# Folding a layernorm into the query projection and copying the attended rows out of PSUM once

## The chip, the cores and the metric

The kernel runs on one core of one Trainium2 chip. The metric is device time in microseconds (us), from one launch to the end of its last instruction. Times before are the median of three runs; the rows come from one profiled execution.

## What is computed

A cross-attention block and a mixture-of-experts feed forward, all in fp32, for 32 batch items of 100 rows and width 512. In short form:

```
def xattn(xn, ctx):                    # xn = layernorm(x), per row
    q, k, v = xn @ WQ.T, ctx @ WK.T, ctx @ WV.T      # 16 heads of 32
    s = einsum('bhqd,bhkd->bhqk', q, k) / sqrt(32)
    s = where(causal, s, -inf)         # so only the first 100 context rows count
    y = einsum('bhqk,bhkd->bhqd', softmax(s), v)
    return merge_heads(y) @ Wfc.T + bfc
x = x + xattn(layernorm(x), ctx)
x = x + ffn(layernorm(x))              # 16 experts by top-k, and one shared expert
```

The layernorm has no learned scale: `(x - mean) / sqrt(var + 1e-5)`. So `xn @ WQ.T` equals `rstd * (x @ (WQ - rowmean(WQ)).T)`, with `rstd` one number per row of x.

## The kernel before, in words

Every fp32 product is made of three products of rounded halves (`product`, lines 80 to 82): high by high, high by low, low by high. So each operand exists twice: ScalarE copies the whole tile to the rounded type (`hi`, the helper `copy` on line 389), and another engine subtracts that from the whole (`lo`, the helper `low_part` on line 87). Which engine does the subtraction is written out by hand, as is the order of all work on every engine.

`attention` runs over 8 groups (g) of 4 batch items, with one step per item (n = 4g + b, b from 0 to 3) and three steps more at the end. `groups` writes out the first group and the last two; the five between run in a loop on the device (`Fori`). The steps are a software pipeline. In step n, TensorE makes the scores of item n (`psA <- kbd, qT`), turns the probabilities of item n-1 through the identity (`psB <- ident, probs`, L792), projects the attended rows of item n-2 (`psD <- wo, yT`), turns the second layernorm of item n-3 (`psC <- ident, xn`, L749), multiplies probabilities and values of item n-1 (`psA <- pT, v`) and makes the values of item n+1 (`psD <- wv, cT`). I call a step with b = 0, 1 or 2 plain. In a step with b = 3, the group-end step, the next group's keys (`psB <- cT, wk`) and queries (`psB <- xT, wq`) are made as well, in chunks 0 to 3 and 4 to 7, and between them the four items' rows x, normalised as `xn`, are turned (`turn(xn, xt_full)`, L749) and split into `xT.hi` and `xT.lo`.

Around the attended rows: the product of probabilities and values leaves head j of each chunk in a strip of 32 partitions of PSUM. ScalarE copies the four strips into `yT.hi` (128x400), VectorE subtracts the four from PSUM into `yT.lo` (`attended`), and the projection of the next step, and the next scores that overwrite `psA`, wait for that (`y_lo`). ScalarE's order in a plain step is: copies of the turned probabilities (`p_hi`), second layernorm, `exponentials` of heads 0 to 3, split of x2, the four strips, exponentials of heads 4 to 7, values, the other eight heads. VectorE inverts the sums per half (`invert`), and GpSimd's step is:

```
if has(n - 2):  ... xr = xres + bias                     # the residual's bias
if has(n):      normalise(n, b, 0)                       # heads 0 to 7
if has(n - 2):  rstd(mv2 ...); offset2 ...               # second layernorm, four small instructions
if has(n):      normalise(n, b, 1)                       # heads 8 to 15
```

SP issues the loads: the key placement for the next item (eight transfers), one x per step, and the transposed context of a whole group (`craw`), which is loaded a group ahead.

Of the kernel before, what the change touches and what calls it, by code (L numbers as in the profile page):

```python
# [21 lines left out]
P = 128  # L22
# [79 lines left out]
def attention(nc, t, logits, handover):  # L102
    ctx = ExitStack()
    with ctx:
# [3 lines left out]
        def sem(name):  # L108
# [4 lines left out]
        xin = sb("xin", [SQ, GB, D])  # L113
        xn = sb("xn", [SQ, D])
        xT = Halves(ctx, nc, "xT", [P, KC, GT])
        craw = handover.craw
        cT = Halves(ctx, nc, "cT", [P, KC, GT])
# [6 lines left out]
        yT = Halves(ctx, nc, "yT", [P, KC, SQ])  # L124
        xres = sb("xres", [SQ, D])
# [7 lines left out]
        mask = sb("mask_sb", [SQ, SQ])  # L133
        bias = sb("bias_sb", [SQ, D])
        stats1 = sb("stats1", [SQ, 2, 6])
        stats2 = sb("stats2", [SQ, 2, 6])
        mv1 = sb("mv1", [SQ, 2, 2])
        mv2 = sb("mv2", [SQ, 2, 2])
        offset2 = sb("offset2", [SQ, 2, 1])
        half = sb("half", [SQ, 1])  # L140
# [7 lines left out]
        WS = 2 * len("kqvo")  # L148
        WB = 3
        assert WB * 2 * D <= 2 * NH * SQ  # L150
        consts_in = sem("consts_in")
        gate_in = sem("gate_in")
# [7 lines left out]
        ln1_stats, ln1_mv, ln1_eps, ln1_rstd, xn_done = (sem(s) for s in  # L160
            ("ln1_stats", "ln1_mv", "ln1_eps", "ln1_rstd", "xn_done"))
        xt_full, xT_hi, xT_lo = sem("xt_full"), sem("xT_hi_s"), sem("xT_lo_s")
# [7 lines left out]
        PV_full, y_hi, y_lo = sem("PV_full"), sem("y_hi"), sem("y_lo")  # L170
# [64 lines left out]
        def _(sp):  # L235
# [7 lines left out]
            def load_x(m, slot):  # L243
                sp.dma_start(xin[:, slot, :], t.x[ds(m * SQ, SQ), :]).then_inc(x_in[slot], 16)

            def load_w(j):
                src = t.w["kqvo"[j // 2]].rearrange("(k p) n -> p k n", p=P)
                sp.dma_start(stage(j), part(src, j)).then_inc(w_in[j % WB], 16)
# [11 lines left out]
            load_x(0, 0)  # L260
# [3 lines left out]
            for m in range(1, GB):  # L264
                load_x(m, m)
            for j in range(2, WS):
# [8 lines left out]
            sp.wait_ge(ctx_lo, GB)  # L275
            load_ctx(1)

            def step(g, b):
# [6 lines left out]
                if has(n + 4):  # L285
                    ge(sp, xn_done, n + 1)
                    load_x(n + 4, b)
                if has(n - 2):
# [32 lines left out]
        def _(pool):  # L321
# [5 lines left out]

            def rstd(mv, slot, stat, eps_done, done, count):
# [5 lines left out]
                pool.tensor_tensor(var, var, half[:, :], ALU.pow).then_inc(done, 1)  # L334
# [6 lines left out]
            rstd(mv1, 0, ln1_mv, ln1_eps, ln1_rstd, 1)  # L341
            pool.memset(kbd.hi[:, :, :].bitcast(f32), 0.0).then_inc(setup, 1)
            pool.memset(kbd.lo[:, :, :].bitcast(f32), 0.0).then_inc(setup, 1)
            for b in range(GB):
                if b < 2:
                    ctx_split(b, b)
                if b + 1 < GB:
                    rstd(mv1, (b + 1) % 2, ln1_mv, ln1_eps, ln1_rstd, b + 2)
# [7 lines left out]

            def step(g, b):
                n = g * GB + b
                if has_next(g, b):
                    for i in (0, 1):  # L360
                        ctx_split(n + 1 + i, i)
                    rstd(mv1, 0, ln1_mv, ln1_eps, ln1_rstd, n + 2)
# [6 lines left out]
                if has_next(g, b):  # L369
                    for i in range(1, GB):  # L370
                        rstd(mv1, i % 2, ln1_mv, ln1_eps, ln1_rstd, n + 2 + i)
                if has(n):
                    normalise(n, b, 0)
                if has(n - 2):
# [5 lines left out]
                                       ALU.mult).then_inc(ln2_offset, 1)  # L380
                if has(n):
# [1065 lines left out]
```

## Time and profile before

| | us |
|---|---|
| median of 3 runs | 1918.04 |
| lowest and highest | 1915.28, 1918.94 |
| the profiled execution | 1918.9 |
| its span in the trace | 1917.4 |
| busy: TensorE, VectorE, ScalarE, GpSimd | 1824.8, 1015.2, 892.5, 428.4 |

The span runs from the first recorded event to the last; what lies around it is 1.5 us. In the trace PE is TensorE's matmul queue, PEld its weight loads, DVE is VectorE, ACT is ScalarE, POOL is GpSimd and SP the queue that issues most transfers. `out<-in` are the program's names, L87 is line 87 of the kernel. A busy TensorE is not TensorE at its peak, since its matmuls overlap.

### The profile page before, as it was taken

How to read it: one execution, taken by the hardware profiler on the slowest of the kernel's cores; microseconds unless marked ns; L12 is line 12 of the kernel's file. 1: busy time of each engine (PE TensorE's matmuls, PEld its weight loads, DVE VectorE, ACT ScalarE, POOL GpSimd, SP SyncE). 2: the span in 40 equal slices, each digit the busy share in tenths (PEclk: the TensorE clock that was granted, in tenths of full speed). 3: DMA queues.
4: the chain of work that ended last, by engine and by line, in shares of the span. 5: the costliest groups of instructions: out<-in, count | busy, mean ns of one | idle time of the engine just before them, and what ended most of it. 6: DMA issues, size and time to landing. Idle time of an engine off the chain costs nothing.

```text
span 1917.4 us, 29006 instructions
## 1 busy us (share of the span) xinstructions
PE 1824.8 (95%) x9756; PEld 1636.5 (85%) x9756; DVE 1015.2 (53%) x1668; ACT 892.5 (47%) x2284; POOL 428.4 (22%) x520
## 2 busy tenths in 40 slices
PE   6799999999998799999999999999999999999996
PEld 5687787887886589999999999999999999999995
DVE  5778878778778434222223554544545554545441
ACT  3666867767768421111112444444444444444431
POOL 2324333334333201300001111221111221221110
PEclk9899999999999799999999999999999999999998
DMA  4233323324225512312232555555555555555521
GB/s 153 56 83 112 115 69 119 95 88 120 71 84 159 185 52 71 68 66 66 66 131 94 165 149 164 149 151 149 145 158 151 159 149 159 148 154 152 160 44 17
DMA packets 129998, 222.82 MB, mean 116 GB/s; under 512 B 47272, under 2 KB 66728, under 8 KB 129932
## 3 DMA queue, kind: packets, MB, share of 16 engines
q1 hardware_dynamic: 114156, 183.56, 31.2%
q0 software_dynamic: 15776, 38.40, 8.9%
q8 instruction: 39, 0.64, 0.1%
q14 instruction: 27, 0.22, 0.0%
HBM read 163.38 MB, written 45.40 MB: 109 GB/s over the span
## 4 chain that ended last, share of the span: by engine, by line
PE 64%; DVE 1%; ACT 1%; POOL 0%; issue 0%; ACTq 0%
PE psG L80 7%; PE psG L82 7%; PE psG L81 7%; PE psU L82 7%; PE psU L81 7%; PE psU L80 7%; PE psY L80 7%; PE psY L81 7%; PE psY L82 7%; PE psY L1189 1%; DVE h_lo L87 0%; DVE hg L1353 0%; POOL out L1126 0%; ACT h_hi L1227 0%; ACT hg L1251 0%
## 5 line engine op out<-in xcount | busy, mean ns | idle before, releaser
L1251 ACT ACTIVATE hg<-psG 128x384 f32<-128x384 f32 (+1 forms) x192 | 95.3, 496 | 615.5 <-PE psU L82 615.5
L1353 DVE TENSOR_TENSOR hg<-psU,hg 128x384 f32<-128x384 f32 (+1 forms) x192 | 108.1, 563 | 469.5 <-ACT hg L1251 469.5
L80 PE MATMUL psY<-dn_hi,h_hi 128*128 128x512 f32 x584 | 229.6, 393 | 2.1 <-DVE h_lo L87 2.1
L82 PE MATMUL psY<-dn_hi,h_lo 128*128 128x512 f32 x584 | 230.7, 395 | 0.0
L81 PE MATMUL psY<-dn_lo,h_hi 128*128 128x512 f32 x584 | 230.1, 394 | 0.0
L440 ACT ACTIVATE probs<-probs,peak 100x100 f32<-100x100 f32 x512 | 186.2, 368 | 9.8 <-DVE peak L636 9.2
L87 DVE TENSOR_TENSOR gu_lo<-gu_raw,gu_hi 128x1024 fp32r<-128x1024 f32 x135 | 165.6, 1227 | 45.0 <-ACT gu_hi L1227 45.0
L87 DVE TENSOR_TENSOR h_lo<-hg,h_hi 128x384 fp32r<-128x384 f32 (+1 forms) x192 | 108.3, 564 | 122.0 <-ACT h_hi L1227 122.0
L1112 POOL DMA_INDIRECT xg<-after_attention_normed,idx_gather x48 | 48.7, 1016 | 549.8 <-PE psY L1189 535.4
L354 POOL TENSOR_TENSOR probs<-probs,total 100x800 f32<-100x800 f32 x64 | 97.6, 1524 | 301.2 <-DVE total L641 300.3
L1227 ACT ACTIVATE h_hi<-hg 128x384 fp32r<-128x384 f32 (+1 forms) x192 | 101.7, 529 | 128.3 <-DVE hg L1353 128.3
L1227 ACT ACTIVATE gu_hi<-gu_raw 128x1024 fp32r<-128x1024 f32 x135 | 141.3, 1047 | 0.0
L80 PE MATMUL psG<-wk_then_tokens_hi,gu_hi 128*128 128x384 f32 (+1 forms) x384 | 133.0, 346 | 3.7 <-DVE gu_lo L87 3.7
L82 PE MATMUL psG<-wk_then_tokens_hi,gu_lo 128*128 128x384 f32 (+1 forms) x384 | 131.5, 343 | 0.0
L81 PE MATMUL psG<-wk_then_tokens_lo,gu_hi 128*128 128x384 f32 (+1 forms) x384 | 131.0, 341 | 0.0
L80 PE MATMUL psG<-xT_hi,gu_hi 128*128 128x384 f32 x384 | 130.7, 340 | 0.0
L80 PEld LDWEIGHTS psY<-dn_hi,h_hi 128*128 128x128 f32 x584 | 109.7, 188 | 23.9 <-issue 2.8
L80 PE MATMUL psU<-wk_then_tokens_hi,gu_hi 128*128 128x384 f32 (+1 forms) x384 | 130.0, 339 | 0.0
L81 PE MATMUL psU<-wk_then_tokens_lo,gu_hi 128*128 128x384 f32 (+1 forms) x384 | 130.0, 339 | 0.0
L82 PE MATMUL psU<-wk_then_tokens_hi,gu_lo 128*128 128x384 f32 (+1 forms) x384 | 130.0, 339 | 0.0
L82 PEld LDWEIGHTS psY<-dn_hi,h_lo 128*128 128x128 f32 x584 | 109.5, 187 | 23.6
L82 PE MATMUL psG<-xT_hi,gu_lo 128*128 128x384 f32 x384 | 129.4, 337 | 0.0
(166 smaller groups left out, 4502.6 us busy)
## 6 DMA issues: line engine op xcount, KB each, us to landing
gu_raw<-in_wgu SPq DMA_DIRECT2D x135, 512.0 KB, 4.1
dn_raw<-in_wdn SPq DMA_DIRECT2D x136, 256.0 KB, 3.2
xin<-in_x SPq DMA_DIRECT2D x32, 200.0 KB
craw<-in_ctxT SPq DMA_DIRECT2D x8, 800.0 KB, 6.4
kbd_hi<-kT_hi SPq DMA_DIRECT2D x128, 50.0 KB, 2.0
kbd_lo<-kT_lo SPq DMA_DIRECT2D x128, 50.0 KB, 2.0
xres<-in_x SPq DMA_DIRECT2D x32, 200.0 KB
after_attention<-x SPq DMA_DIRECT2D x32, 200.0 KB
```

The source lines that it names most:

```text
L80: nc.tensor.matmul(out, lhs.hi[li], rhs.hi[ri], start=first, stop=False)
L81: nc.tensor.matmul(out, lhs.hi[li], rhs.lo[ri], start=False, stop=False)
L82: return nc.tensor.matmul(out, lhs.lo[li], rhs.hi[ri], start=False, stop=last)
L87: return eng.tensor_tensor(lo, whole, hi.bitcast(f32), ALU.subtract)
L354: pool.tensor_tensor(scores, scores, total[:, b % 2, heads].unsqueeze(2).broadcast_to([SQ, HH, SQ]), ALU.mult).then_inc(normed, 1)
L440: last = nc.scalar.activation(scores, scores, ACT.Exp, bias=peak[:, b % 2, h:h + 1], scale=DK ** -0.5, accum_out=total[:, b % 2, h:h + 1])
L1112: pool.indirect_dma_start(xg[:, i, :], None, t.xn2, bass.IndirectOffsetOnAxis(ap=idx_gather[:, i:i + 1], axis=0))\
L1189: last = nc.tensor.transpose(X[:, k * P:(k + 1) * P], xg[:, i, k * P:(k + 1) * P], ident[:, :])
L1227: return nc.scalar.activation(out, in_, ACT.Copy)
L1251: nc.scalar.activation(hg[:, f % 2, 0:n], G[f % 2][:, 0:n], ACT.Gelu).then_inc(gelu_done, 1)
L1353: nc.vector.tensor_tensor(hg[:, f % 2, 0:n], U[f % 2][:, 0:n], hg[:, f % 2, 0:n], ALU.mult)\
```

## The change

1. The four turns of x per group, with their normalisation, go. x comes transposed from memory (`xT`), is split into halves by ScalarE and GpSimd in two pieces per group, and shares the buffer `craw` with the context. The mean is taken out of the query weights once, at the start: products with a tile of ones/512 give the mean over the input features, VectorE subtracts it, and the halves are made from the centred weights. The factor `rstd` goes into the mask instruction, which becomes one `scalar_tensor_tensor`: scores times `rstd`, plus mask. The statistics of x are still made by VectorE, an item per step.
2. ScalarE copies the four attended strips from PSUM into a plain fp32 tile `yf`, waits for its own copies, and copies `yf` to `yT.hi` in one instruction of 128x400. GpSimd subtracts `yT.hi` from `yf`, in its queue behind the first `normalise`. The next scores wait for `y_taken`, the four copies; the projection waits for `y_lo` as before.
3. All groups are written out; there is no device loop in `attention`.
4. The context of the next group is loaded in step b = 2, and the turned x of the group after next in step b = 3, into the same buffer.

```diff
 def groups(eng, step):
-    for b in range(GB):
-        step(0, b)
-    with eng.Fori(1, NG - 2) as g:
-        for b in range(GB):
-            step(g, b)
-    for g in (NG - 2, NG - 1):
+    for g in range(NG):
         for b in range(GB):
             step(g, b)
...
 @block.sync
-            load_x(0, 0)
             load_ctx(0)
             load_w(0)
             load_w(1)
+            sp.dma_start(xin[:, :, :], t.w["q"].rearrange("(k p) n -> p k n", p=P)).then_inc(wq_in, 16)
+            sp.wait_ge(ctx_lo, GB)
+            load_xraw(0)
+            load_w(2)
+            sp.wait_ge(wq_lo, 1)
+            for m in range(GB):
                 load_x(m, m)
-            for j in range(2, WS):
+            for j in range(3, WS):
...
             place_keys(0)
-            sp.wait_ge(ctx_lo, GB)
-            load_ctx(1)
+            sp.wait_ge(xT_lo, 2)
+            load_xraw(1)
...
+                if b == 2 and g < NG - 1:
+                    sp.wait_ge(xT_lo, 2 * g + 4)
+                    load_ctx(g + 1)
...
-                if b == 3 and not (isinstance(g, int) and g >= NG - 2):
+                if b == 3 and g < NG - 2:
                     sp.wait_ge(ctx_lo, n + 5)
-                    load_ctx(g + 2)
+                    load_xraw(g + 2)
 @block.gpsimd
+            def x_split(g, i):
+                pool.wait_ge(xT_hi, 2 * g + i + 1)
+                s = slice(2 * i * SQ, 2 * (i + 1) * SQ)
+                low_part(nc.gpsimd, xT.lo[:, :, s], xraw[:, :, s], xT.hi[:, :, s]).then_inc(xT_lo, 1)
+            def attended(n):
+                pool.wait_ge(y_hi, n)
+                low_part(nc.gpsimd, yT.lo[:, :, :], yf[:, :, :], yT.hi[:, :, :]).then_inc(y_lo, 1)
             def step(g, b):
+                if b in (0, 1) and g < NG - 1:
+                    x_split(g + 1, b)
                 if has_next(g, b):
                     for i in (0, 1):
                         ctx_split(n + 1 + i, i)
-                    rstd(mv1, 0, ln1_mv, ln1_eps, ln1_rstd, n + 2)
...
                 if has(n):
                     normalise(n, b, 0)
+                if has(n - 1):
+                    attended(n)
                 if has(n - 2):
                     rstd(mv2, b % 2, ln2_mv, ln2_eps, ln2_rstd, n - 1)
...
+                if has_next(g, b):
+                    rstd1(g + 1)
                 if has(n):
                     normalise(n, b, 1)
 @block.scalar
-            for j in range(3):
+            for j in range(2):
                 w_split(j)
-            for b in range(GB):
-                kq_hi(b, b + 1)
-                xT_split(b, b)
-                if b < 3:
-                    w_split(3 + b)
-            for j in (6, 7):
+            kq_hi(0, 1)
+            act.wait_ge(wq_centred, 1)
+            copy(w["q"].hi[:, :, :], xin[:, :, :]).then_inc(wq_hi, 1)
+            kq_hi(1, 2)
+            for i in range(2):
+                x_split(0, i)
+            w_split(2)
+            kq_hi(2, 3)
+            w_split(3)
+            kq_hi(3, 4)
+            for j in (4, 5):
                 w_split(j)
...
+                if b in (0, 1) and g < NG - 1:
+                    x_split(g + 1, b)
...
                     for j in range(HC):
                         q = slice(DK * j, DK * (j + 1))
-                        copy(yT.hi[q, :, :], A[q, :, j * SQ:(j + 1) * SQ]).then_inc(y_hi, 1)
+                        last = copy(yf[q, :, :], A[q, :, j * SQ:(j + 1) * SQ])
+                    last.then_inc(y_taken, 1)
+                    act.wait_ge(y_taken, n)
+                    copy(yT.hi[:, :, :], yf[:, :, :]).then_inc(y_hi, 1)
 @block.vector
+            kq_lo(0, 1)
+            dve.wait_ge(wq_mean, 1)
+            nc.vector.tensor_tensor(xin[:, :, :], xin[:, :, :], A[:, 0, :].unsqueeze(1).broadcast_to([P, KC, D]),
+                                    ALU.subtract).then_inc(wq_centred, 1)
+            kq_lo(1, 2)
+            dve.wait_ge(wq_hi, 1)
+            low_part(nc.vector, w["q"].lo[:, :, :], xin[:, :, :], w["q"].hi[:, :, :]).then_inc(wq_lo, 1)
...
-                nc.vector.tensor_tensor(
-                    scores.rearrange("p (c j) k -> p c j k", j=HC),
-                    A[0:SQ, chunks, 0:HC * SQ].rearrange("p c (j k) -> p c j k", j=HC),
-                    mask[:, :].unsqueeze(1).unsqueeze(1).broadcast_to([SQ, KC // 2, HC, SQ]),
-                    ALU.add).then_inc(masked, 1)
+                nc.vector.scalar_tensor_tensor(
+                    scores.rearrange("p (c j) k -> p c (j k)", j=HC),
+                    A[0:SQ, chunks, 0:HC * SQ],
+                    mv1[:, n % (2 * GB), 1:2],
+                    mask[:, :].unsqueeze(1).broadcast_to([SQ, KC // 2, HC * SQ]),
+                    ALU.mult, ALU.add).then_inc(masked, 1)
...
-            def attended(n):
-                for j in range(HC):
-                    dve.wait_ge(y_hi, HC * (n - 1) + j + 1)
-                    q = slice(DK * j, DK * (j + 1))
-                    last = low_part(nc.vector, yT.lo[q, :, :], A[q, :, j * SQ:(j + 1) * SQ], yT.hi[q, :, :])
-                last.then_inc(y_lo, 1)
...
+                if has(n + 4):
+                    ln1(n + 4)
                 if has(n + 1):
                     v_split(b + 1, n + 1)
 @block.tensor
-            for b in range(GB):
+            kq(0, 1)
+            pe.wait_ge(wq_in, 16)
+            for k in range(KC):
+                last = nc.tensor.matmul(A[:, 0, :], ones, xin[:, k, :], start=k == 0, stop=k == KC - 1)
+            last.then_inc(wq_mean, 1)
+            for b in range(1, GB):
                 kq(b, b + 1)
-                pe.wait_ge(xn_done, b + 1)
-                ge(pe, xT_lo, b)
-                turn(xn, xt_full)
-            pe.wait_ge(xT_lo, GB)
-            pe.wait_ge(w_lo, 4)
+            pe.wait_ge(xT_lo, 2)
+            pe.wait_ge(wq_lo, 1)
...
-                    ge(pe, y_lo, n - 1)
+                    ge(pe, y_taken, n - 1)
...
-                    x_turn(g, n + 1, 0)
...
-                    x_turn(g, n + 2, 1)
                     kq(2, uses_kq(g, 2))
-                    x_turn(g, n + 3, 2)
                     kq(3, uses_kq(g, 3))
...
-                    x_turn(g, n + 4, 3)
```

## Rows read from the trace of the kernel before

**Rows 1.** The profile's page, part 1: busy us by engine (share), x instructions.
```profile
PE 1824.8 (95%) x9756; PEld 1636.5 (85%) x9756; DVE 1015.2 (53%) x1668; ACT 892.5 (47%) x2284; POOL 428.4 (22%) x520
```

**Rows 2.** Windows by stage: stretch, length, busy us (instructions) by engine, clock, DMA.
```profile
0.00:45.54 45.54, 27.67 (x124) 25.79 (x125) 24.54 (x34) 16.84 (x25) 12.10 (x19) 0.93 0.51 162
...
119.91:492.72 372.81, 351.99 (x2002) 292.89 (x2000) 298.99 (x550) 265.70 (x950) 138.41 (x190) 1.00 0.34 99
492.72:566.90 74.18, 70.45 (x402) 58.65 (x400) 59.37 (x110) 53.10 (x190) 27.69 (x38) 1.00 0.31 89
...
655.47:1917.40 1261.93, 1243.88 (x6556) 1154.25 (x6556) 525.73 (x778) 456.06 (x753) 198.86 (x205) 0.99 0.43 124
```

**Rows 3.** TensorE's waits, 60 to 700 us: releaser, total us, times, longest.
```profile
PE psB L792 <- POOL probs L354: 19.4, 25, 5.3
...
PE psA L80 <- DVE yT_lo L87: 5.9, 22, 0.3
```

**Rows 4.** Timeline, one plain step: start, us, engine, line, operation [idle <- releaser].
```profile
514.39 0.40 PE L80 MATMUL psD<-wv_hi,cT_hi 128*100 128x512 f32 x1
...
514.59 2.06 ACT L389 ACTIVATE yT_hi<-psA 32x400 fp32r<-32x400 f32 x4 [0.18 <-PE psA L82]
...
515.12 2.32 DVE L87 TENSOR_TENSOR yT_lo<-psA,yT_hi 32x400 fp32r<-32x400 f32 x4
...
518.25 0.60 ACT L389 ACTIVATE v_hi<-psD 100x512 fp32r<-100x512 f32 x1
...
518.57 0.19 DVE L641 RECIPROCAL total<-total 100x8 f32<-100x8 f32 x1
...
518.84 1.52 POOL L354 TENSOR_TENSOR probs<-probs,total 100x800 f32<-100x800 f32 x1 [6.82 <-DVE total L641]
...
520.42 0.89 PE L792 MATMUL psB<-ident,probs 100*100 100x100 f32 x8 [0.43 <-POOL probs L354]
520.45 0.21 POOL L332 TENSOR_SCALAR mv<-mv 100x1 f32<-100x1 f32 x1
...
521.09 0.46 PE L80 MATMUL psD<-wo_hi,yT_hi 128*100 128x512 f32 x1
...
522.05 1.53 POOL L354 TENSOR_TENSOR probs<-probs,total 100x800 f32<-100x800 f32 x1
...
523.92 0.85 PE L792 MATMUL psB<-ident,probs 100*100 100x100 f32 x8
...
527.16 0.40 PE L80 MATMUL psD<-wv_hi,cT_hi 128*100 128x512 f32 x1
```

**Rows 5.** Timeline of the written-out group-end step, from its context split on.
```profile
536.46 2.39 POOL L87 TENSOR_TENSOR cT_lo<-craw,cT_hi 128x400 fp32r<-128x400 f32 x2
...
539.91 0.42 PE L80 MATMUL psB<-cT_hi,wk_then_tokens_hi 128*128 128x400 f32 x1 [0.84 <-DVE pT_lo L87]
...
547.54 0.56 PE L749 MATMUL psC<-ident,xn 100*128 100x100 f32 x4 [0.34 <-DVE xn L561]
...
550.93 0.56 PE L749 MATMUL psC<-ident,xn 100*128 100x100 f32 x4 [0.45 <-DVE xn L561]
```

**Rows 6.** Prices: one timeline row, then groups by line (busy us, mean ns).
```profile
14.07 1.03 POOL L87 TENSOR_TENSOR cT_lo<-craw,cT_hi 128x400 fp32r<-128x400 f32 x1
...
L624 DVE TENSOR_TENSOR probs<-psA,mask_sb 100x800 f32<-100x800 f32 x64 | 62.8, 982 | 13.7 <-PE psB L792 6.9 <-PE psA L82 6.8
...
L87 POOL TENSOR_TENSOR cT_lo<-craw,cT_hi 128x400 fp32r<-128x400 f32 x16 | 22.1, 1402 | 0.0
...
L389 ACT ACTIVATE cT_hi<-craw 128x400 fp32r<-128x400 f32 x32 | 14.5, 524 | 4.1 <-DMA craw<-in_ctxT 4.1
```

**Rows 7.** Timeline: the first product of the kernel and the last projection.
```profile
15.16 0.70 PE L80 MATMUL psB<-cT_hi,wk_then_tokens_hi 128*128 128x400 f32 x1 [15.16 <-POOL cT_lo L87]
...
635.20 0.75 PE L80 MATMUL psD<-wo_hi,yT_hi 128*100 128x512 f32 x1 [2.94 <-DVE yT_lo L87]
```

**Rows 8.** The profile's page, part 6: transfers, KB each, us from issue to landing.
```profile
craw<-in_ctxT SPq DMA_DIRECT2D x8, 800.0 KB, 6.4
```

More of the change, by code:

```diff
@@ L124, in attention @@
         yT = Halves(ctx, nc, "yT", [P, KC, SQ])
+        yf = sb("yf", [P, KC, SQ])
         xres = sb("xres", [SQ, D])
@@ L132, in attention @@
         ident = sb("ident", [P, P])
-        mask = sb("mask_sb", [SQ, SQ])
+        mask = sb("mask_sb", [SQ, HC * SQ])
         bias = sb("bias_sb", [SQ, D])
-        stats1 = sb("stats1", [SQ, 2, 6])
+        stats1 = sb("stats1", [SQ, 6])
         stats2 = sb("stats2", [SQ, 2, 6])
-        mv1 = sb("mv1", [SQ, 2, 2])
+        mv1 = sb("mv1", [SQ, 2 * GB, 2])
         mv2 = sb("mv2", [SQ, 2, 2])
         offset2 = sb("offset2", [SQ, 2, 1])
-        half = sb("half", [SQ, 1])
+        half = sb("half", [SQ, GB])
+        ones = probs[:, 1, NH * SQ - P:NH * SQ]
         peak = sb("peak", [SQ, 2, NH])
@@ L146, in attention @@
         Dk = ctx.enter_context(nc.psum_tensor("psD", [P, 512], f32))
-        WS = 2 * len("kqvo")
+        WORDER = "kvo"
+        WS = 2 * len(WORDER)
         WB = 3
-        assert WB * 2 * D <= 2 * NH * SQ
+        assert WB * 2 * D <= 2 * NH * SQ - P
         consts_in = sem("consts_in")
+        wq_in, wq_mean, wq_centred, wq_hi, wq_lo = (sem(s) for s in
+            ("wq_in", "wq_mean", "wq_centred", "wq_hi_s", "wq_lo_s"))
+        xraw_in, ones_set = sem("xraw_in"), sem("ones_set")
         gate_in = sem("gate_in")
@@ L333, in rstd @@
                 pool.wait_ge(eps_done, count)
-                pool.tensor_tensor(var, var, half[:, :], ALU.pow).then_inc(done, 1)
+                pool.tensor_tensor(var, var, half[:, 0:1], ALU.pow).then_inc(done, 1)
             def ctx_split(m, b):
@@ L339, in ctx_split @@
                 low_part(nc.gpsimd, cT.lo[:, :, s], craw[:, :, s], cT.hi[:, :, s]).then_inc(ctx_lo, 1)
-            rstd(mv1, 0, ln1_mv, ln1_eps, ln1_rstd, 1)
             pool.memset(kbd.hi[:, :, :].bitcast(f32), 0.0).then_inc(setup, 1)
             pool.memset(kbd.lo[:, :, :].bitcast(f32), 0.0).then_inc(setup, 1)
-            for b in range(GB):
[L345 to L348, printed above, removed]
+            for b in range(2):
+                ctx_split(b, b)
+            for i in range(2):
+                x_split(0, i)
+            rstd1(0)
             def normalise(n, b, half):
@@ L392, in w_split, with x_split @@
                 act.wait_ge(w_in[j % WB], 16 * (j // WB + 1))
-                copy(part(w["kqvo"[j // 2]].hi, j), stage(j)).then_inc(w_hi, 1)
-            def xT_split(m, b):
-                act.wait_ge(xt_full, m + 1)
-                copy(xT.hi[:, :, b * SQ:(b + 1) * SQ], C[:, 0:KC * SQ].rearrange("p (k n) -> p k n", k=KC))\
-                    .then_inc(xT_hi, 1)
+                copy(part(w[WORDER[j // 2]].hi, j), stage(j)).then_inc(w_hi, 1)
+            def x_split(g, i):
+                if i == 0:
+                    act.wait_ge(xraw_in, 16 * (g + 1))
+                s = slice(2 * i * SQ, 2 * (i + 1) * SQ)
+                copy(xT.hi[:, :, s], xraw[:, :, s]).then_inc(xT_hi, 1)
             def ctx_split(m, b, g):
@@ L604, in _ @@
                 kq_lo(i, i + 1)
+                ln1(i - KC)
             v_split(0, 0)
@@ L718, in step @@
                     x2T_split(b, n)
-                if nxt:
-                    xT_split(n + 4, 3)
-                if has(n - 1):
-                    attended(n)
                 if nxt:
@@ L799, in x2_turn @@
                 if b == 3:
-                    if has(n + 4):
-                        pe.wait_ge(xT_lo, n + 5)
-                    else:
-                        pe.wait_ge(lg_done, g)
+                    ge(pe, x2T_lo, n - 3)
+                    pe.wait_ge(lg_done, g)
                 else:
@@ L1426 @@
         "wdn": np.ascontiguousarray(wdn),
-        "mask": np.where(np.tril(np.ones((SQ, SQ), bool)), 0.0, NEG).astype(np.float32),
+        "mask": np.tile(np.where(np.tril(np.ones((SQ, SQ), bool)), 0.0, NEG).astype(np.float32), (1, HC)),
         "row_base": ((np.arange(TT)[None, :] * (P // E) + np.arange(P)[:, None] // E) * SQ).astype(np.float32),
```

113 lines of the change are left out of this document (41 added, 72 removed).

## The prediction, made before the changed kernel was run

> **What bounds the kernel now.** The share of busy time comes first [rows 1]: TensorE is busy 95% of the span, so at first sight any of its work that goes is time gained. The windows by stage [rows 2] qualify that. The feed forward, 1262 of 1917 us, keeps TensorE at 99% and is not touched. All of the change lies in the first 655 us, where TensorE has gaps: in the five groups that run in the loop it is busy 352.0 of 372.8 us. The same windows give the periods: (492.72 - 119.91) / 5 = 74.56 us for a group inside the loop and 74.18 us for the group that is written out behind it. The list of TensorE's waits [rows 3] says what the gaps are: most of all the normalised probabilities from GpSimd (19.4 us), then the low part of the attended rows from VectorE (5.9 us).
>
> The timeline of one plain step [rows 4] shows how they come about. I count from the first value product at 514.39 to the next at 527.16: 12.77 us. ScalarE copies the four head strips (514.59 to 516.65), then takes the exponentials of heads 4 to 7, and at 518.25 goes on to the values. VectorE subtracts the four strips (515.12 to 517.44), then makes the second peaks, and only then inverts the sums at 518.57. GpSimd normalises from 518.84 to 520.36, and TensorE's turn of the probabilities, ready for 0.43 us, starts at 520.42. The output projection follows at 521.09 with no wait. Its input, the low part of the attended rows, has been there since 517.44. So each plain step hangs on one chain: attended copies, exponentials, reciprocal, normalise, turn. The low part has 3.65 us of slack beside it.
>
> **The change, part by part.**
>
> *The attended rows (plain step).* ScalarE's four copies keep their price, and a fifth, of 128x400, comes behind them and a wait on ScalarE's own copies. A 128x400 copy takes 0.52 us [rows 6]. No row shows ScalarE waiting on itself; GpSimd goes from one instruction to the next in 0.09 us, 520.36 to 520.45 [rows 4], so I take 0.6 us for both. VectorE loses the four subtractions, so the second peaks no longer hold the reciprocal back; it follows the exponentials. These end at about 518.22 + 0.6 = 518.82, the reciprocal at 519.14, normalise runs 519.22 to 520.74, and the turn starts at 520.80, 0.38 us later than now. The subtraction now stands in GpSimd's queue behind that normalise. GpSimd's price for a 128x400 subtraction is 1.03 us alone and 1.40 us in the mean [rows 6]; the lower bound is half of a normalise of 800, 0.76 us. I take 1.03. It ends at 521.86 and the projection starts at 521.92, 0.83 us late. Behind it wait four small instructions for the second layernorm and the second normalise, now 520.45 to 522.05 and 522.05 to 523.58. They become 521.89 to 523.49 and 523.49 to 525.02. The second turn, now at 523.92, starts at 525.07, later than the projection ends (524.75). From there all is as now: **the plain step grows by 1.15 us**, to 13.9. With 0.76 us it grows by 0.88, with 1.40 by 1.52.
>
> The mean of 1.40 us comes from group-end steps, where VectorE subtracts two SBUF tiles at the same time; there two GpSimd pieces take 2.39 us [rows 5]. In the plain step VectorE then runs bn_stats, the value subtraction and the mask, of which the last two read PSUM. The Trainium skill ("SBUF — State Buffer", Who interferes with whom) says that a VectorE instruction with at most one SBUF input doesn't contend with GpSimd; by that rule 1.03 holds and 1.40 doesn't. The Trainium skill's "GPSIMD Engine Reference" (3.1) gives about 2.6 cycles per element for two inputs; my estimate from it at 1.2 GHz is 0.87 us, which would take 0.16 us off each step, 3.7 us off the sum; its advice there, to leave elementwise work to VectorE, speaks against this move.
>
> How many steps pay: those that project behind a plain step, items 2 to 31 without the seven group starts, 23. The group starts don't, since the long group-end step gives GpSimd time. 23 x 1.15 = **+26.4 us**. Scores now need only the four copies, which frees TensorE's short wait of about 0.24 us a step, 5.9 us in all [rows 3]; it gains nothing while the turn behind them waits for normalise.
>
> *The folded layernorm.* Four turns of xn go from each of seven group-end steps. In the written-out one [rows 5] the second starts at 547.54 and the third at 550.93; with the idle time ahead and up to the next product the four cost 0.35, 0.97, 0.95 and 0.28, together 2.55 us: 7 x 2.55 = **-17.9 us**. With them go VectorE's and ScalarE's instructions on them, which aren't on the path. The key projection at 539.91 waits for VectorE's turned probabilities, behind the context split; that split waits for the port behind GpSimd's normalise, which is 1.15 us late, so I let the delay pass on (counted above).
>
> *What is added for it.* The split of x, two pieces per group in steps 0 and 1, costs ScalarE twice 0.5 us and GpSimd twice 1.03 per piece [rows 6]. GpSimd's comes ahead of the bias, so the residual and then the value products may come up to 2.06 us late. The turn that follows the scores waits 0.43 us for normalise now [rows 4], and 0.43 + 0.38 + 0.24 = 1.05 us once normalise is later and the scores earlier; GpSimd's idle 6.82 us takes up more, so I count it as hidden. At worst 1.0 us in 14 steps would show, 14 us. ScalarE's piece delays the turned probabilities by 0.9 us, which the late second turn covers. The statistics, one bn_stats and one bn_aggr per item, move into VectorE's time freed by the attended rows (2.3 us). The mask with its scale has the same 800 elements from PSUM; I price it as now, 0.98 us [rows 6]. An upper bound of twice that would put about 1 us on each plain step.
>
> *Queues.* The context for the next group is issued in step 2, one step ahead in place of a whole group, behind the key placement and the x load; it lands in 6.4 us [rows 8] and is wanted a step later: hidden. The same buffer takes the turned x in step 3, which is the longest of the four.
>
> *Written-out groups.* Five groups leave the loop: 5 x (74.56 - 74.18) = **-1.9 us** [rows 2]. The written-out group has more code to fetch and is no slower for it.
>
> *Opening and end.* The first product waits until 15.16 for GpSimd's part of the context [rows 7], behind the first layernorm; that can come at about 12. But the query weights now pass four mean products (some 2 us by the 0.46 us of a 512-column product [rows 4]), centring, copy and low part one after another, 2048 elements per partition each (about 2.5, 2.3 and 2.5 us by the 800-element mask and the 400-element copy [rows 6]); the x loads and the last weights queue behind on SP, and ScalarE's key copies behind those weights. I take **+2 us** for the first scores (45.54 now [rows 2]), with -3 (only the early start) and +5 (if the last weights land late besides) as bounds. At the end the last projection waits for the low part already (2.94 us [rows 7]): 0.6 more copy and 1.03 for 0.57 us, with 0.3 us one step before: **+1.3 us**.
>
> *Sum.* 26.4 - 17.9 - 1.9 + 2 + 1.3 = +9.9 us. The profiled execution took 1918.9 us, 1.5 more than its span and 0.9 above the median of the three runs, 1918.0. On the median that is **1928 us**, +0.5%.
>
> **The rivals.**
>
> *The subtraction pays the contended price* (1.40 us): 23 x 0.37 = 8.5 us more, 1936. For it: the mean [rows 6]. Against: GpSimd's bias and normalise keep their times beside the same VectorE work.
>
> *The group-end step swallows its share.* If the key projection starts right behind the router, because VectorE has no statistics and less of a queue ahead of the context split, seven of the 23 delays vanish: 8 us less, 1920, no change to be measured. Against: GpSimd's own two pieces, 536.46 to 538.85 [rows 5], are needed as well, and they follow its normalise.
>
> *Faster: the low part arrives in time.* GpSimd is idle 6.82 us before the first normalise [rows 4]; a subtraction there would be done before 519. If it doesn't stand behind normalise in effect, the plain steps stay near 12.8 us, the 26.4 us fall away and the turns' gain stays: about 1902. It decides at 521.09: ready before, and TensorE sees no new wait. Against: the code puts it behind normalise, and a queue runs in order.
>
> **How the numbers follow.** As worked out 0.52, contended 0.18, swallowed 0.18, in time 0.12. A change under 0.2% (3.8 us) can't be told from none here. Slower takes the first two, less a little for a sum that comes out small: 0.68; same 0.19; faster 0.13. The range is 1914 to 1940: it leaves out the last rival, and covers 0.88 to 1.52 us per step and the opening's bounds.
>
> **What would show it.** In the changed profile the plain step should be 13.9 us; TensorE's first projection product should wait for yT_lo from GpSimd, and its turns for probs, over 35 us together; the turns of xn should be gone and the group-end step about 1.4 us shorter; GpSimd's 128x400 subtraction should read 1.03 us. I am wrong if the projection shows no wait on GpSimd, if the mask costs over 1.2 us, or if the opening moves by more than 5 us.

## The result, and the profile after

The changed kernel takes 1925.59 us in the median (1922.91 to 1927.71, 8 runs), the kernel before 1917.76 us beside it (1915.14 to 1921.46, 8 runs): ratio 1.0044, 95% interval 1.0033 to 1.0055. It is 7.8 us slower. The forecast was 1928, slower. The sum came out; three of its terms did not, and the experiments say which.

The page after, part 1, busy time by engine (before: [rows 1]): VectorE lost 91 us, GpSimd gained 48, TensorE is as busy as before.

```profile
PE 1821.4 (95%) x9636; PEld 1627.3 (85%) x9636; DVE 923.8 (48%) x1477; ACT 905.8 (47%) x2299; POOL 476.6 (25%) x520
```

The windows by stage after (before: [rows 2]), from first scores to first scores: the opening, five groups, the seventh group, the feed forward.

```profile
0.00:50.20 50.20, 30.29 (x117) 25.93 (x117) 22.09 (x27) 15.96 (x22) 12.85 (x15) 0.90 0.52 165
122.81:494.74 371.93, 348.43 (x1921) 286.58 (x1920) 241.77 (x430) 274.33 (x960) 168.32 (x190) 1.00 0.38 111
494.74:568.86 74.12, 69.72 (x385) 57.28 (x384) 48.10 (x86) 54.88 (x192) 33.64 (x38) 1.00 0.35 100
```

The opening is 4.66 us longer. A group went from 74.56 (looped) or 74.18 (written out) to between 74.1 and 74.2, and in one of the five to 75.3 (74.39 in the mean): nearly nothing, though four turns left it. The last group and what follows, up to the first feed-forward product, went from 88.57 to 92.51 us. The feed forward itself is equal (1261.9 and 1262.1 us). In all 4.7 - 2.7 (the seven groups up to 568.86) + 3.9 + 0.2 = 6.1 us of span.

TensorE's waits, 60 to 700 us, after (before: [rows 3]): releaser, total us, times, longest. The wait for the probabilities grew by 9.0 us; GpSimd's low part of the attended rows is named once, at the last projection.

```profile
PE psB L803 <- POOL probs L380: 28.4, 26, 5.4
PE psB L80 <- DVE pT_lo L87: 10.7, 7, 3.3
...
PE psD L80 <- POOL yT_lo L87: 3.8, 1, 3.8
```

The timeline of one plain step after, without a split of x, from its first value product at 517.65 to the next at 530.98 and the copy behind it (before: [rows 4]).

```profile
517.65 0.48 PE L80 MATMUL psD<-wv_hi,cT_hi 128*100 128x512 f32 x1
517.66 2.02 ACT L422 ACTIVATE yf<-psA 32x400 f32<-32x400 f32 x4
519.71 0.54 ACT L422 ACTIVATE yT_hi<-yf 128x400 fp32r<-128x400 f32 x1
520.15 0.36 ACT L479 ACTIVATE probs<-probs,peak 100x100 f32<-100x100 f32 x1
...
521.51 0.19 ACT L479 ACTIVATION_READ_ACCUMULATOR probs<-probs,peak 100x1 f32 x1
521.72 0.60 ACT L422 ACTIVATE v_hi<-psD 100x512 fp32r<-100x512 f32 x1
521.73 0.20 DVE L672 RECIPROCAL total<-total 100x8 f32<-100x8 f32 x1 [2.38 <-ACT probs L479]
522.01 1.53 POOL L380 TENSOR_TENSOR probs<-probs,total 100x800 f32<-100x800 f32 x1 [5.20 <-DVE total L672]
523.49 1.05 POOL L87 TENSOR_TENSOR yT_lo<-yf,yT_hi 128x400 fp32r<-128x400 f32 x1
523.59 0.89 PE L803 MATMUL psB<-ident,probs 100*100 100x100 f32 x8 [0.75 <-POOL probs L380]
524.60 0.47 PE L80 MATMUL psD<-wo_hi,yT_hi 128*100 128x512 f32 x1
526.11 1.52 POOL L380 TENSOR_TENSOR probs<-probs,total 100x800 f32<-100x800 f32 x1
527.69 0.89 PE L803 MATMUL psB<-ident,probs 100*100 100x100 f32 x8
530.98 0.39 PE L80 MATMUL psD<-wv_hi,cT_hi 128*100 128x512 f32 x1
...
531.18 2.02 ACT L422 ACTIVATE yf<-psA 32x400 f32<-32x400 f32 x4 [0.18 <-PE psA L82]
```

The shape is the one forecast, at half to two thirds of the size. From the first copy of the attended rows to the turn it is 5.93 us where it was 5.83, to the projection 6.94 (6.50), to the second turn 10.03 (9.33). The step takes 13.33 us, not 13.9; counted from first copy to first copy it is 13.52, since its first value product came 0.20 us late (below). The turn's eight transposes and the gap behind them, 523.59 to 524.60, are 0.34 us longer than before: that is the wait for the low part, which the list of waits doesn't name.

Prices after (before: [rows 6]): the groups by line, busy us, mean ns. Then the opening and the last projection (before: [rows 7]).

```profile
L380 POOL TENSOR_TENSOR probs<-probs,total 100x800 f32<-100x800 f32 x64 | 97.6, 1526 | 304.4 <-DVE total L672 304.4
L87 POOL TENSOR_TENSOR yT_lo<-yf,yT_hi 128x400 fp32r<-128x400 f32 x32 | 33.7, 1054 | 13.7 <-ACT yT_hi L422 13.7
...
L654 DVE SCALAR_TENSOR_TENSOR probs<-psA,mv,mask_sb 100x800 f32<-100x800 f32 x64 | 66.6, 1043 | 9.6 <-PE psA L82 8.8 <-issue 0.8
```

```profile
11.35 0.67 PE L80 MATMUL psB<-cT_hi,wk_then_tokens_hi 128*128 128x400 f32 x1 [11.35 <-DVE wk_then_tokens_lo L87]
...
24.66 6.52 POOL L87 TENSOR_TENSOR xT_lo<-craw,xT_hi 128x800 fp32r<-128x800 f32 x2 [16.11 <-ACT xT_hi L422]
...
31.22 0.70 PE L80 MATMUL psB<-xT_hi,wq_hi 128*128 128x400 f32 x1 [4.29 <-POOL xT_lo L87]
...
640.85 0.75 PE L80 MATMUL psD<-wo_hi,yT_hi 128*100 128x512 f32 x1 [3.78 <-POOL yT_lo L87]
```

**One instruction that nobody had priced.** The second step of a group carries a piece of the split of x, and in five of the six middle groups takes 13.8 us, 0.5 more than the third. In one it took 14.78. Two views of VectorE and GpSimd, the first from that group, the second from a usual one:

```profile
217.69 1.32 DVE L667 TENSOR_SCALAR peak<-peak 100x8 f32<-100x8 f32 x1
217.71 1.28 POOL L400 TENSOR_TENSOR xres<-xres,bias_sb 100x512 f32<-100x512 f32 x1
...
515.48 0.17 DVE L667 TENSOR_SCALAR peak<-peak 100x8 f32<-100x8 f32 x1
515.52 1.29 POOL L400 TENSOR_TENSOR xres<-xres,bias_sb 100x512 f32<-100x512 f32 x1
```

VectorE's multiplication of the peaks (the row maxima of the scores, eight numbers per row) takes 0.17 us, or 1.32 us when it ends with GpSimd's bias addition. They start within 0.04 us of each other in both groups. Most runs below turn on that row.

The 0.5 us of the usual group has another source, since the multiplication keeps its 0.17 us there. The usual step that ends at 517.65, on ScalarE, VectorE and TensorE:

```profile
511.26 0.86 ACT L422 ACTIVATE xT_hi<-craw 128x800 fp32r<-128x800 f32 x1
512.54 1.05 DVE L87 TENSOR_TENSOR pT_lo<-psB,pT_hi 100x400 fp32r<-100x400 f32 x2 [0.95 <-ACT pT_hi L422]
...
515.75 0.34 PE L82 MATMUL psA<-pT_hi,v_lo 100*128 100x400 f32 x1
516.28 0.42 PE L80 MATMUL psA<-pT_hi,v_hi 100*128 100x400 f32 x1 [0.18 <-DVE pT_lo L87]
516.90 0.69 DVE L691 TENSOR_TENSOR x<-psD,xres 100x512 f32<-100x512 f32 x1 [0.29 <-issue]
517.27 0.35 PE L82 MATMUL psA<-pT_hi,v_lo 100*128 100x400 f32 x1
```

ScalarE copies its piece of x ahead of the turned probabilities, so VectorE waits 0.95 us for them (0.19 us in the next step), and the low parts of the turned probabilities that TensorE's third chunk needs come later. Products of one kind start some 0.18 us apart here; between the second and the third chunk it is 0.53 us, 0.35 more. The value product at 517.65 starts 0.38 us behind its forerunner, 0.20 more: it waits for VectorE's addition at 516.90, which by the code waits for GpSimd's bias (to 516.81; the row names no releaser), moved back by the x piece ahead of it.

### The profile page after: what moved, and what is told of

It reads as the page before. It is cut to its first block, busy times and chain, and to the rows that moved or that the text cites. A ratio compares the mean times of both kernels' runs of the same rounds, so it can differ in the third digit from the quotient of the medians.

```text
span 1923.5 us, 27400 instructions
## 1 busy us (share of the span) xinstructions
PE 1821.4 (95%) x9636; PEld 1627.3 (85%) x9636; DVE 923.8 (48%) x1477; ACT 905.8 (47%) x2299; POOL 476.6 (25%) x520
## 4 chain that ended last, share of the span: by engine, by line
PE 64%; DVE 1%; ACT 1%; POOL 0%; issue 0%; ACTq 0%
PE psG L80 7%; PE psG L82 7%; PE psG L81 7%; PE psU L82 7%; PE psU L80 7%; PE psU L81 7%; PE psY L80 7%; PE psY L81 7%; PE psY L82 7%; PE psY L1185 1%; DVE h_lo L87 0%; DVE hg L1349 0%; POOL out L1122 0%; ACT h_hi L1223 0%; ACT hg L1247 0%
## 5 line engine op out<-in xcount | busy, mean ns | idle before, releaser
L82 PEld LDWEIGHTS psY<-dn_hi,h_lo 128*128 128x128 f32 x584 | 109.5, 188 | 23.6
```

Source lines behind the costliest of these rows:

```text
L82: return nc.tensor.matmul(out, lhs.lo[li], rhs.hi[ri], start=False, stop=last)
```

## The experiments

Each was timed in five rounds beside the kernel before (medians 1915.7 to 1917.7). The table has the steps of a usual group in each profile, from one first value product to the next: step 0 holds the second half of the query and key products and the first scores, step 3 the first half; steps 0 and 1 carry the split of x where there is one. The last column is the mean of the peaks' multiplication between 119 and 565 us.

| kernel | time | ratio, 95% | step 0 | 1 | 2 | 3 | group | peaks, ns |
|---|---|---|---|---|---|---|---|---|
| before (loop) | 1917 | | 20.82 | 12.90 | 12.91 | 27.92 | 74.55 | 172 |
| written out only | 1915.05 | 0.9990 (0.9979-1.0000) | 20.84 | 12.77 | 12.79 | 27.63 | 74.03 | 172 |
| changed | 1925.59 | 1.0044 (1.0033-1.0055) | 21.02 | 13.84 | 13.35 | 25.96 | 74.17 | 281 |
| fold, old attended path | 1913.31 | 0.9977 (0.9968-0.9987) | 20.99 | 14.07 | 12.91 | 25.13 | 73.10 | 342 |
| low part early | 1919.69 | 1.0012 (1.0003-1.0020) | 21.00 | 14.30 | 13.08 | 25.35 | 73.73 | 320 |
| split of x later | 1938.20 | 1.0113 (1.0095-1.0130) | 21.98 | 15.00 | 13.53 | 25.96 | 76.47 | 664 |
| the same, with one wait | 1920.47 | 1.0024 (1.0015-1.0032) | 20.80 | 13.42 | 13.53 | 25.95 | 73.70 | 205 |
| fold, old path, x behind peaks | 1905.19 | 0.9940 (0.9922-0.9957) | 20.79 | 12.90 | 12.90 | 25.13 | 71.72 | 172 |
| low part early, x behind peaks | 1909.31 | 0.9958 (0.9943-0.9972) | 20.78 | 13.08 | 13.08 | 25.35 | 72.29 | 172 |
| fold, old path, peaks by ScalarE | 1907.77 | 0.9960 (0.9947-0.9972) | 20.99 | 13.27 | 12.91 | 25.22 | 72.39 | |

**Fold with the old attended path.** ScalarE's four copies and VectorE's four subtractions of before come back, and GpSimd's subtraction goes; all else is as changed. In the main:

```diff
-                        last = copy(yf[q, :, :], A[q, :, j * SQ:(j + 1) * SQ])
-                    last.then_inc(y_taken, 1)
-                    act.wait_ge(y_taken, n)
-                    copy(yT.hi[:, :, :], yf[:, :, :]).then_inc(y_hi, 1)
+                        copy(yT.hi[q, :, :], A[q, :, j * SQ:(j + 1) * SQ]).then_inc(y_hi, 1)
...
-                if has(n - 1):
-                    attended(n)
```

> The changed kernel with the attended rows split as in the kernel before: four copies by ScalarE and four subtractions by VectorE, no copy of the rows in SBUF. The fold, the written-out groups and the split of x stay. The difference to the changed kernel (1925.6 us) is the price of the new attended path. As forecast (1.15 us in each of 23 steps and 1.3 at the end) that is 27.7 us: 1898, ratio 0.990. As I read the trace of the changed kernel, where the plain steps are only 0.45 to 1.08 us longer and the first of them carries the split of x as well, it is about 0.5 us in 16 steps and some more at the end: 1915, ratio 0.998. The plain step without a split of x should be 12.8 us again in both; in the second reading the step with it stays near 13.3.

Measured 1913.31. The attended path costs the changed kernel 12.3 us here, less than half of the 27.7 of the forecast. And the second step didn't go to 12.8 or 13.3 but grew to 14.07. Its timeline: GpSimd's x piece and then its bias, VectorE's multiplication of the peaks, and the third chunk of the attended rows on TensorE.

```profile
506.77 1.91 POOL L87 TENSOR_TENSOR xT_lo<-craw,xT_hi 128x800 fp32r<-128x800 f32 x1
508.64 1.27 POOL L394 TENSOR_TENSOR xres<-xres,bias_sb 100x512 f32<-100x512 f32 x1
508.93 1.01 DVE L655 TENSOR_SCALAR peak<-peak 100x8 f32<-100x8 f32 x1
...
510.56 0.42 PE L80 MATMUL psA<-pT_hi,v_hi 100*128 100x400 f32 x1 [1.13 <-DVE pT_lo L87]
```

The multiplication begins 0.3 us into the bias and ends with it. Behind it on VectorE stand the low parts of the turned probabilities, and TensorE waits 1.13 us for them.

**Low part early.** GpSimd subtracts the attended rows before the first normalise.

```diff
+                if has(n - 1):
+                    attended(n)
                 if has(n):
                     normalise(n, b, 0)
-                if has(n - 1):
-                    attended(n)
```

> The changed kernel with one edit: GpSimd subtracts the attended rows ahead of the first normalise of the step, in its idle time, not behind it. If the place in GpSimd's queue is the cost, as forecast, the projection follows the turn with no wait and the second turn comes earlier; with the price forecast (0.83 and 1.15 us, 23 steps) about 1900, with the smaller delay that the trace shows (0.35 to 0.5 us in some 16 to 23 steps) 1915 to 1918. Rival: the longer ScalarE chain (the fifth copy ahead of the exponentials) is the cost, and the turn of the probabilities stays where it is; then the step stays near 13.3 and the time above 1922.

Measured 1919.69. The wait of the projection is gone (504.36 to 505.04, 0.68 us from turn to projection as before) and the third step fell to 13.08. But the second step grew to 14.30: with the second normalise earlier, the bias came earlier too, onto the peaks again (0.85 us there). A miss in size, for a reason that neither expectation had.

```profile
504.36 0.89 PE L803 MATMUL psB<-ident,probs 100*100 100x100 f32 x8 [0.71 <-POOL probs L380]
505.04 0.45 PE L80 MATMUL psD<-wo_hi,yT_hi 128*100 128x512 f32 x1
```

**Split of x later.** In the changed kernel ScalarE's piece moves behind `scale_x2`, GpSimd's behind the bias.

> The changed kernel with the split of x moved within its step: ScalarE copies it behind the second layernorm's scaling and not ahead of the turned probabilities, and GpSimd subtracts behind the bias. As forecast the split is hidden where it stands: no difference to the changed kernel, 1925 to 1927. As I read the trace, ScalarE's 0.86 us ahead of the turned probabilities delays the mask, the peaks and the third chunk of the attended rows by about 0.5 us in the second step of each group: seven times 0.5 and up to seven times 0.2, so 1920.5 to 1922, and the step between the first two value products falls from 13.85 to 13.3 us.

Measured 1938.20, 12.6 us slower than the changed kernel: both expectations fell. Now the longer x piece is what the multiplication meets: it begins beside the bias, and is held until the x piece behind that has ended.

```profile
524.71 1.28 POOL L398 TENSOR_TENSOR xres<-xres,bias_sb 100x512 f32<-100x512 f32 x1
525.78 2.09 DVE L667 TENSOR_SCALAR peak<-peak 100x8 f32<-100x8 f32 x1
525.95 1.90 POOL L87 TENSOR_TENSOR xT_lo<-craw,xT_hi 128x800 fp32r<-128x800 f32 x1
...
528.50 0.42 PE L80 MATMUL psA<-pT_hi,v_hi 100*128 100x400 f32 x1 [1.34 <-DVE pT_lo L87]
```

I put my theory of ScalarE's 0.86 us aside for another: the multiplication of the peaks can't run beside a GpSimd instruction. This run doesn't refute the first one, since it moved ScalarE's piece and GpSimd's together. Four runs tested the second.

**Fold, old path, x behind the peaks.** The later place of x, and GpSimd begins its piece only when the first peaks of the step are multiplied.

```diff
+                if b in (0, 1) and g < NG - 1:
+                    pool.wait_ge(shift_done, 2 * n + 1)
+                    x_split(g + 1, b)
```

> The kernel with the old attended path and the fold (1913.3 us), with the split of x moved: ScalarE copies it behind the second layernorm's scaling, and GpSimd subtracts behind the bias and only when VectorE's small multiplication of the peaks (100x8, 0.17 us) is done. Theory: that multiplication can't run beside a GpSimd instruction and waits for its end; the split of x pushed GpSimd's bias onto it, so it took 1.01 us and the third chunk of the attended rows came late. Then the second step of a group falls from 14.06 to 12.9 to 13.0 us, seven times: 1904.5 to 1906. Rival: ScalarE's 0.86 us, or GpSimd's 1.9 us wherever they stand, are what costs; then the step stays above 13.5 and the time above 1910.

Measured 1905.19, 7 to 8 us less than with x where the change had it (by the ratios and by the medians); the second step is 12.90, equal to the third. The same three instructions, apart now:

```profile
498.24 1.28 POOL L392 TENSOR_TENSOR xres<-xres,bias_sb 100x512 f32<-100x512 f32 x1
499.63 0.17 DVE L656 TENSOR_SCALAR peak<-peak 100x8 f32<-100x8 f32 x1
499.88 1.93 POOL L87 TENSOR_TENSOR xT_lo<-craw,xT_hi 128x800 fp32r<-128x800 f32 x1 [0.36 <-DVE peak L656]
```

**Low part early, x behind the peaks.** Both edits on the changed kernel.

> The changed kernel with the low part of the attended rows ahead of the first normalise (1919.7 us) and the split of x placed as in the run beside it, behind the peaks' multiplication. Same theory: the step of 14.30 falls to 13.1, seven times: 1911. What is then left over the run beside it is the price of the new attended path in its better place: 0.15 to 0.25 us in each step and 2 to 3 us at the end, 5 to 7 us. Rival as beside it: above 1916.

Measured 1909.31. What the attended path costs in its better place is 4.1 us by the medians, under the 5 to 7 that I expected. The two profiles differ by 7.0 us from the first scores to the first feed-forward product (0.57 in each of six groups, 1.7 in the first, 0.6 in the last, 1.3 behind); the profiled execution of this run was the longest of its six, 1914.46 us.

**The later split with that one wait.** One line added to the run at 1938.20, nothing else.

> The earlier run in which the split of x stood later in its step (1938.2 us), with one wait more: GpSimd begins its piece only when VectorE's small multiplication of the first peaks of the step is done. Everything else as there, the attended rows behind the first normalise too. If the multiplication is held up by the GpSimd instruction beside it, as the runs since say, the 15.0 us step falls to 13.4 and the 21.98 one to 20.8 or 21.0: seven times some 2.5 to 2.8 us, 1918 to 1921. Rival: ScalarE's later copy or the later end of GpSimd's queue made that run slow; then it stays above 1930.

Measured 1920.47: one wait on GpSimd, which does no work, is worth some 17 us. With the run above it also prices the place behind the normalise, 73.70 against 72.29: 1.4 us a group.

**The peaks multiplied by ScalarE.** The kernel "fold, old attended path" with x where the change put it; VectorE's multiplication goes, ScalarE makes it ahead of the exponentials.

```diff
-                nc.vector.tensor_scalar(top, top, -DK ** -0.5, None, ALU.mult).then_inc(shift_done, 1)
...
+                    nc.scalar.activation(top, top, ACT.Copy, scale=-DK ** -0.5).then_inc(shift_done, 1)
```

> The kernel with the old attended path and the fold (1913.3 us), with the split of x where it was, and with the multiplication of the peaks by ScalarE and not by VectorE, ahead of the exponentials that use it. GpSimd's and TensorE's instructions are the same. If VectorE's multiplication beside GpSimd's bias was the cost, the second step of a group (14.06) comes down to within 0.2 us of the third one (12.9), which may itself grow by 0 to 0.3 us for ScalarE's longer chain: 1905 to 1912. Rival: the step is long for GpSimd's late bias or ScalarE's copy of x; then it stays above 13.7.

Measured 1907.77, ratio 0.9960 (0.9947 to 0.9972). The second step fell from 14.07 to 13.27 with GpSimd's instructions the same, so VectorE's multiplication beside GpSimd was 0.80 of its 1.16 us of excess. The last 0.36 us, more than the 0.2 I had allowed, remain while x stands there. By the trace they are ScalarE's copy of x:

```profile
498.95 1.06 DVE L87 TENSOR_TENSOR pT_lo<-psB,pT_hi 100x400 fp32r<-100x400 f32 x2 [0.94 <-ACT pT_hi L414]
...
502.04 0.34 PE L82 MATMUL psA<-pT_hi,v_lo 100*128 100x400 f32 x1
502.49 0.42 PE L80 MATMUL psA<-pT_hi,v_hi 100*128 100x400 f32 x1
```

VectorE waits 0.94 us for ScalarE's turned probabilities, behind the copy of x (0.18 us in the next step), and the third chunk comes 0.27 us late; from there to the next value product TensorE has no gap (503.48 to 503.66), so the late bias holds nothing up here. No run moves ScalarE's copy alone.

**Written out only.**

> The kernel before with only the loop over the five middle groups written out. As forecast, 5 x 0.38 = 1.9 us less: 1915.6, ratio 0.999. Rival: the larger code costs more at the seams, no gain, ratio 1.000.

Measured 1915.05 beside 1916.99, 1.9 us less; the interval just reaches no change, so the forecast is borne out in size and not proven. A group fell from 74.55 to 74.03.

**The opening.** ScalarE splits x while the centred query weights are awaited, and `load_w(3)` and `load_w(4)` go before the x rows. First on the changed kernel, then on the 1905.19 one.

```diff
             kq_hi(0, 1)
+            for i in range(2):
+                x_split(0, i)
+            kq_hi(1, 2)
             act.wait_ge(wq_centred, 1)
```

> The changed kernel with two edits in the opening: ScalarE splits x while it waits for the centred query weights, and the last value weights and the first output weights are loaded before the x rows, not behind the wait for the low part of the query weights. The first query product waited for GpSimd's low part of x until 31.22 us; it should start near 27, and the first scores come at 45 to 46 us where they came at 50.20: 1921, ratio 1.0015 to 1.0025. Rival: the lower TensorE clock or the loads set the first scores and the opening gains under 1 us.

> The first run of this call with the opening as in the earlier run with two edits there (x split while the centred weights are awaited, weights loaded before the x rows). The first scores at 46 us where that kernel had 51; by the earlier run, where some 3 of 4.4 us were left at the end, another 1.5 to 4 us: 1901 to 1904, ratio to before 0.992. Rival: nothing is left of it, 1905.

Measured 1924.22 (ratio 1.0033, 1.0021 to 1.0044) and 1901.33 (0.9917, 0.9902 to 0.9931). In the profile of the first the first query product started at 27.00 and the first scores came at 45.85, but only 1.4 us were left in its time, and 3.9 in that of the second. In that profile two of the middle groups took 75.2 us, where one had (75.3). In its opening GpSimd's split is quicker, and TensorE now waits inside the query products:

```profile
17.01 3.75 POOL L87 TENSOR_TENSOR xT_lo<-craw,xT_hi 128x800 fp32r<-128x800 f32 x2 [8.52 <-ACT xT_hi L424]
...
37.22 0.70 PE L80 MATMUL psB<-xT_hi,wq_hi 128*128 128x400 f32 x1 [5.62 <-DVE qT_lo L87]
```

ScalarE stood 6.70 us at the last half of the output weights, which land late and which nothing needs yet; the query copies were behind it. One more edit puts that half behind the first values, on ScalarE and VectorE.

> The fastest run so far (1901.3 us) with one edit more in the opening: ScalarE and VectorE split the last half of the output weights behind the query copies and the first values, not ahead of them. In the trace of the earlier run with two edits in the opening, that half landed late (ScalarE waited 6.70 us for it) and the query copies stood behind it, so TensorE waited 5.6 us for a query buffer. If that is where the opening's gain went, the wait goes and the first scores come at 41 to 43 us where they came at 47.65 and 45.85: 1896 to 1898, ratio to before 0.990. Rival: the placed keys or the x rows, which land late as well, hold the scores instead: 1900 to 1902.

Measured **1894.07**, ratio 0.9877 (0.9861 to 0.9894), first scores at 38.96: better than expected by 2 us, and 23.6 us faster than the kernel before (1917.65 beside it). The fold pays once x is split out of the way, the attended rows stay as they were, and no late weight stands ahead of the queries.

## Why the prediction came out, and where it was wrong

*The time and the sign* came out, the sum behind them less so: +26.4 for the attended rows was about 11 us too much, and the split of x and the opening, which I had at 0 and +2, made up for some 7 of it. That the total came within 2.5 us of the measured one is luck.

*The plain step, 1.15 us: the step that failed.* With x out of the way the attended path costs 0.5 and 0.6 us in plain steps and 0.8 in the group-end one (13.42, 13.53 and 25.95 against 12.90, 12.90 and 25.13): 7 x 2.0 and 1.3 in the last group's two, 15.3 in place of 26.4. The failing terms are ScalarE's and the reciprocal's. The fifth copy held ScalarE for 0.44 us (519.71 to the exponentials at 520.15), not 0.6. And I let 0.32 us pass between the exponentials' end and the reciprocal; it follows by 0.03 us (521.70 to 521.73). In the kernel before it came 0.35 us after them, since VectorE's subtractions and peaks stood ahead of it, so the fifth copy cost the turn just 0.10 us and not 0.38. The second turn came 0.70 us later and not 1.15: 0.28 of the difference is this, and the rest lies on GpSimd, where the second normalise moved by 0.89 us against the first and not by 1.06. GpSimd's subtraction was right: 1.05 us, 1.03 forecast, at the uncontended price, and right behind the normalise. The estimate of 0.87 us by the Trainium skill ("GPSIMD Engine Reference", 3.1) was too low for it. The rival of 1.40 us is refuted, and "in time" too: the subtraction did stand behind the normalise, and taking it away from there gains 1.4 us a group.

*The folded layernorm, -2.55 us per group:* 27.63 became 25.13, 2.50 in the group-end step. Right; but with the fold each plain step is longer by 0.12 us (12.78 to 12.90), so a group gains 2.31 (74.03 to 71.72). What of that is the longer mask, and what the statistics that moved, no run separates. "Swallowed" did not happen: 0.8 of the delay stayed in step 3.

*The split of x, "hidden": wrong.* Two things failed. I had ScalarE's delay of the turned probabilities covered by the late second turn; it isn't, and costs 0.36 us in the second step with the old attended path, about as much in the usual group of the changed kernel. And I looked at GpSimd's idle time, where what counted was that its queue moved by 1.9 us against VectorE's multiplication of the peaks. In the kernel before, the bias ended at 524.82 us and the multiplication began at 525.04, clear by 0.22 us:

```profile
523.54 1.28 POOL L368 TENSOR_TENSOR xres<-xres,bias_sb 100x512 f32<-100x512 f32 x1
525.04 0.17 DVE L636 TENSOR_SCALAR peak<-peak 100x8 f32<-100x8 f32 x1
```

With the old attended path the split costs 1.4 us a group (73.10 against 71.72): 0.80 for the multiplication, 0.36 for ScalarE's copy, and 0.2 in step 0 (20.99 against 20.79), whose cause is open. In the changed kernel it costs 0.5 in a usual group (74.17 against 73.70), where the multiplication began 0.02 to 0.04 us ahead of the bias and went free, and 1.1 more in the one group where it didn't. The Trainium skill ("SBUF — State Buffer", Who interferes with whom) lists `tensor_scalar` among the VectorE operations that can take the port shared with GpSimd for a whole instruction, and says that the second to issue is blocked. The traces agree: 0.17 us alone, up to 2.11 beside GpSimd, and each multiplication that took over 0.19 us ended within 0.04 us of the end of a GpSimd instruction. I had used that section for the subtraction only, and without the condition that it sets there, that VectorE isn't in a mode that takes both its ports; I hadn't gone through every VectorE instruction that the moved GpSimd work would meet.

*Written-out groups, -1.9:* the run gives 1.9 in the time, with an interval that reaches 0. *The mask:* 1043 ns, priced at 982.

*The opening, +2 with +5 as bound:* 4.66 in this profile. The profiled executions spread: 42.51 and 45.54 with the old opening, 46.77 to 51.93 with the new one in eight, so the term was about +5, the upper bound. The first product did come early (11.35, 15.16 before), but TensorE then waited 4.29 us for GpSimd's split of x, which I hadn't named, and the first query product started as late as before (31.22, 31.10 before). Behind it the named cause was right, weights that land late with the queries behind them, but I had left it to the bound. *The end, +1.3:* the last value product to the first feed-forward product is 56.4 us after and 54.1 before, +2.2, of which the fold alone gives some 0.7 (55.0 with the fold and the old path, 54.3 written out only).

*What was to show it:* I wrote that no wait of the projection on GpSimd would prove me wrong. The list of waits shows it only once; the timeline shows 0.34 us behind the turn. The two waits named were to come to over 35 us together and come to 32.2. The group-end step was to be 1.4 us shorter and is 1.7 (25.96 against 27.63).

## What to carry to other kernels

Before a queue is lengthened or shifted, list every instruction of the neighbour that shares a port with it and see by how much each now misses; a margin of 0.2 us between two engines is a price, not a detail. Where a small instruction stands on the path and a large one doesn't, make the large one wait for it. A run that moves two pieces of work at once clears neither of them: look in its trace for both. And keep what is needed late, and lands late, out of the queue ahead of what is needed now.

## What the hardware did that I had not expected

A 100x8 `tensor_scalar` with all operands in SBUF, 0.17 us alone, waited for the end of GpSimd's instruction: 1.32 us beside the bias, and 2.09 us beside the end of the bias and the whole x piece behind it. Who comes first can't be read off the record's starts: in the changed kernel it began 0.02 us ahead of the bias twice, and was held once (217.69 and 217.71) and not the other time (367.19 and 367.21). VectorE's reductions (0.98 us in the mean) and its operations with one input in PSUM (the mask 1.04, a low part of the turned probabilities 0.56) had the same means in the changed kernel and in the run at 1938.20, where the multiplications took 281 and 664 ns. GpSimd's two pieces of x took 6.52 us beside two VectorE subtractions with both inputs in SBUF (the low parts of the query and value weights), and 3.75 us where its only neighbour was VectorE's centring, which has one input in PSUM.
